# Steps 1 and 2 reordered, block 4's statistics placed sooner, and the negated mean times 1/std moved from VectorE to GpSimd

### What is the reference?

```python
norm = layernorm(x) * (1 + scale) + shift, zero where mask is off
fwd  = gelu(norm @ ssm_w1 + ssm_b1) @ ssm_w2 + ssm_b2      # exact gelu, 256 -> 256 -> 256
bwd  = the same with bwd_w1, bwd_b1, bwd_w2, bwd_b2
x    = x + gate * where(mask, fwd + bwd, 0)
ff   = layernorm(x) * (1 + scale_mlp) + shift_mlp
h    = gelu_tanh(ff @ ff_w1 + ff_b1)                       # 256 -> 512 -> 256
y    = x + gate_mlp * (h @ ff_w2 + ff_b2)
```

### What does the change do?

Every step's `neg_mean_rstd` (nmr = -mean * rstd) leaves VectorE; VectorE writes the negated mean beside the variance, and GpSimd multiplies it by rstd right behind the power. `vare` gets two buffers. Block 4's statistics and variance move from step 2 into step 1. Step 2 no longer goes through `step` on VectorE and GpSimd but is written out: the residual of block 0 and the scale rows of block 4 stand ahead of the low part of chunk 2, and the low parts of block 3's input behind it. On ScalarE the gelu of chunk 2 stands ahead of the high parts of block 3. One of the ten warm-up matmuls is gone.

```diff
--- before.py
+++ after.py
@@ -39,7 +39,7 @@
 PARTS = ((0, 2), (2, 1), (3, 1))
 HALF = KD * D
 CONDB = 8
-WARM = (6, 4)
+WARM = (6, 3)
 ONES = 32
 
 
@@ -95,8 +95,9 @@
         table = sb("table", [P, 1])
         stats = sb("stats", [P, NT, 6])
         mv = [sb(f"mv{q}", [P, NT, 2]) for q in range(2)]
+        negm = [sb(f"negm{q}", [P, NT]) for q in range(2)]
         nmr = [sb(f"nmr{q}", [P, NT]) for q in range(2)]
-        vare = sb("vare", [P, NT])
+        vare = [sb(f"vare{q}", [P, NT]) for q in range(2)]
         mhalf = sb("mhalf", [P, NT])
         rstd = [sb(f"rstd{q}", [P, NT]) for q in range(2)]
 
@@ -255,7 +256,11 @@
 
             def reciprocal_std(b, q):
                 pool.wait_ge(s_var, b + 1)
-                nc.gpsimd.tensor_tensor(rstd[q][:], vare[:], mhalf[:], ALU.pow).then_inc(s_rstd, 1)
+                nc.gpsimd.tensor_tensor(rstd[q][:], vare[q][:], mhalf[:], ALU.pow).then_inc(s_rstd, 1)
+
+            def neg_mean_rstd(b, q):
+                pool.wait_ge(s_rstd, b + 1)
+                nc.gpsimd.tensor_tensor(nmr[q][:], negm[q][:], rstd[q][:], ALU.mult).then_inc(s_nmr, 1)
 
             def add_bias(b, f, j):
 
@@ -293,6 +298,7 @@
                                     ALU.mult).then_inc(s_silu, 1)
             pool.wait_ge(s_const, 1)
             reciprocal_std(0, 0)
+            neg_mean_rstd(0, 0)
             split_lo(w1_lo[0], w1[0], w1_hi[0], 0, s_whi, 1)
             split_lo(w1_lo[0], w1[0], w1_hi[0], 1, s_whi2, 1)
             split_lo(w2_lo[0], w2[0], w2_hi[0], 0, s_whi, 2)
@@ -301,16 +307,16 @@
             split_lo(w2_lo[0], w2[0], w2_hi[0], 1, s_whi, 3)
 
 
-            def step(i, q, fprev, fnext, second=False, tail=False, split=None):
-
-
-                if not second:
-                    add_bias(i - 2, fprev[0], 1)
+            def step(i, q, fprev, fnext, tail=False, split=None):
+
+
+                add_bias(i - 2, fprev[0], 1)
                 if split:
                     for h in range(2):
                         split_lo(*split[:3], h, s_wsplit_hi, split[3] + h)
                 if not tail:
                     reciprocal_std(i + 2, q)
+                    neg_mean_rstd(i + 2, q)
                 add_bias(i - 1, fprev[1], 0)
                 if not tail:
                     add_shift(i + 2, fnext)
@@ -326,6 +332,7 @@
                                     ALU.add).then_inc(s_norm, 1)
 
             reciprocal_std(3, 1)
+            neg_mean_rstd(3, 1)
             pool.wait_ge(s_b2sum, 1)
             pool.wait_ge(s_gate, 1)
             for f in range(2):
@@ -333,9 +340,13 @@
                                         ALU.mult).then_inc(s_gateb, 1)
             pool.wait_ge(s_gateb, 2)
             add_bias(0, 0, 0)
+            reciprocal_std(4, 0)
+            neg_mean_rstd(4, 0)
             add_bias(0, 0, 1)
             add_shift(3, 0)
-            step(2, 0, (0, 0), 0, second=True)
+
+            add_bias(1, 0, 0)
+            add_shift(4, 0)
             with pool.Fori(1, PAIRS - 1) as k:
                 step(2 * k + 1, 1, (0, 0), 0)
                 step(2 * k + 2, 0, (0, 0), 0)
@@ -472,8 +483,8 @@
             gelu(2, 0, 0, 1)
             act.wait_ge(s_scaled, 1)
             normalise(4, 0, 0)
+            gelu(2, 0, 0, 2)
             n_high(3, 1)
-            gelu(2, 0, 0, 2)
             gelu(2, 0, 0, 3)
             with act.Fori(1, PAIRS - 1) as k:
                 step(2 * k + 1, 1, 0, 0)
@@ -506,18 +517,15 @@
                 if NT - 1 in tiles:
                     ins.then_inc(s_stat, 1)
 
-            def variance(b, q):
+            def variance(b, q, centred=True):
 
                 for t in range(NT):
                     ins = nc.vector.bn_aggr(mv[q][:, t, :], stats[:, t, :])
                 ins.then_inc(s_aggr, 1)
                 dve.wait_ge(s_aggr, b + 1)
-                nc.vector.tensor_scalar(vare[:], mv[q][:, :, 1], EPS, None, ALU.add).then_inc(s_var, 1)
-
-            def neg_mean_rstd(b, q):
-                dve.wait_ge(s_rstd, b + 1)
-                nc.vector.scalar_tensor_tensor(nmr[q][:], mv[q][:, :, 0], -1.0, rstd[q][:],
-                                               ALU.mult, ALU.mult).then_inc(s_nmr, 1)
+                if centred:
+                    nc.vector.tensor_scalar(negm[q][:], mv[q][:, :, 0], -1.0, None, ALU.mult)
+                nc.vector.tensor_scalar(vare[q][:], mv[q][:, :, 1], EPS, None, ALU.add).then_inc(s_var, 1)
 
             def scale_rows(b, f):
                 dve.wait_ge(s_T, b)
@@ -582,7 +590,7 @@
                 dve.wait_ge(s_adabg, 16)
                 nc.vector.tensor_tensor(gates[:], ps_o[:, 2:4, :], adabg[:], ALU.add).then_inc(s_gate, 1)
 
-            def step(i, q, fprev, fnext, second=False, last=False, tail=False):
+            def step(i, q, fprev, fnext, last=False, tail=False):
 
 
                 if not tail:
@@ -593,17 +601,12 @@
                     variance(i + 2, q)
                 residual(i - 2, fprev[0])
                 g_low(i, q, 1)
-                if not tail:
-                    neg_mean_rstd(i + 2, q)
-                if second:
-                    g_low(i, q, 2)
                 if not last:
                     n_low(i + 1, 1 - q)
                 gate_half(i - 1, fprev[1], 0)
                 if not tail:
                     scale_rows(i + 2, fnext)
-                if not second:
-                    g_low(i, q, 2)
+                g_low(i, q, 2)
                 g_low(i, q, 3)
                 gate_half(i - 1, fprev[1], 1)
 
@@ -623,7 +626,6 @@
             variance(0, 0)
 
             shift0, scale0 = embed_rows(0)
-            neg_mean_rstd(0, 0)
             dve.wait_ge(s_emb, 1)
             centre_scale(0, range(HEAD), scale0)
             dve.wait_ge(s_emb, 2)
@@ -643,7 +645,7 @@
             n_low(0, 0)
             tile_stats(1, 0, 1)
             dve.wait_ge(s_stat, 2)
-            variance(1, 1)
+            variance(1, 1, centred=False)
             dve.wait_ge(s_rows, 1)
             centre_scale(1, range(HEAD, NT), scale1[0])
             g_low(0, 0, 0)
@@ -657,7 +659,7 @@
             n_low(1, 1)
             tile_stats(2, 0, 0, tiles=(2, 3))
             dve.wait_ge(s_stat, 3)
-            variance(2, 0)
+            variance(2, 0, centred=False)
             dve.wait_ge(s_over, 1)
             dve.wait_ge(s_head, 2)
             centre_scale(2, range(HEAD), scale1[0])
@@ -669,20 +671,30 @@
             tile_stats(3, 0, 1)
             dve.wait_ge(s_stat, 4)
             g_low(1, 1, 0)
-            dve.wait_ge(s_rstd, 3)
             variance(3, 1)
             g_low(1, 1, 1)
             dve.wait_ge(s_gate, 1)
             gate_half(0, 0, 0, first=True)
             g_low(1, 1, 2)
+            tile_stats(4, 0, 0)
             g_low(1, 1, 3)
             n_low(2, 0)
-            neg_mean_rstd(3, 1)
             gate_half(0, 0, 1)
+            dve.wait_ge(s_stat, 5)
+            variance(4, 0)
             scale_rows(3, 0)
             dve.wait_ge(s_mask, 1)
             dve.wait_ge(s_rows1, 1)
-            step(2, 0, (0, 0), 0, second=True)
+
+            g_low(2, 0, 0)
+            residual(0, 0)
+            g_low(2, 0, 1)
+            gate_half(1, 0, 0)
+            scale_rows(4, 0)
+            g_low(2, 0, 2)
+            n_low(3, 1)
+            g_low(2, 0, 3)
+            gate_half(1, 0, 1)
             with dve.Fori(1, PAIRS - 1) as k:
                 step(2 * k + 1, 1, (0, 0), 0)
                 step(2 * k + 2, 0, (0, 0), 0)
```

### Where does the old version spend its time?

How to read it: one execution, slowest core, us unless ns; L and a number is a source line. 1 busy time by engine, 2 the same in 40 slices (tenths; PEclk the granted TensorE clock), 3 DMA queues, 4 the chain that set the end, 5 groups by cost and what they waited for, 6 DMA issues and landing times.

```text
span 218.7 us, 3690 instructions
## 1 busy us (share of the span) xinstructions
PE 209.1 (96%) x1322; PEld 185.4 (85%) x1322; DVE 172.5 (79%) x370; ACT 133.0 (61%) x233; POOL 112.5 (51%) x82
## 2 busy tenths in 40 slices
PE   7799999966999999999999999999999999999994
PEld 2578988855899989999889999899999999899893
DVE  6699976929979787899999799787888788554745
ACT  4379657392666749496497748494857657454600
POOL 2465393607564462947756563656474664424420
PEclk9999999997899999999999999999999999999999
DMA  6998820000000000000000000020202002020205
GB/s 196 359 404 270 269 79 0 3 1 0 0 0 3 0 3 0 0 0 0 3 0 0 0 3 0 3 99 0 96 0 96 0 10 86 0 96 0 96 3 192
DMA packets 5201, 12.96 MB, mean 59 GB/s; under 512 B 706, under 2 KB 1090, under 8 KB 5188
## 3 DMA queue, kind: packets, MB, share of 16 engines
q1 hardware_dynamic: 5042, 12.72, 16.0%
q10 hardware_dynamic: 146, 0.07, 0.1%
HBM read 8.60 MB, written 4.19 MB: 58 GB/s over the span
## 4 chain that ended last, share of the span: by engine, by line
PE 85%; DVE 6%; ACT 4%; DMA 2%; issue 1%; SPq 1%; DVEq 0%; ACTq 0%
PE ps_o L783 39%; PE ps_h L765 38%; PE ps_n L748 6%; DMA adaw<-ada_w 2%; ACT xhat L383 2%; PE ps_o L728 2%; DVE g_lo L537 1%; DVE n_lo L532 1%; ACT g_hi L431 1%; ACT ps_h L428 1%; DVE X L556 1%; PE ps_n L783 1%; DVE stats L505 1%; PE ps_h L728 1%; DVE norm L525 1%
## 5 line engine op out<-in xcount | busy, mean ns | idle before, releaser
L428 ACT ACTIVATE ps_h<-ps_h,cond 128x512 f32<-128x512 f32 x64 | 41.9, 655 | 59.8 <-PE ps_h L765 59.5
L783 PE MATMUL ps_o<-w_hi,g_hi 128*128 128x256 f32 x252 | 72.7, 289 | 1.9 <-DVE g_lo L537 1.9
L783 PE MATMUL ps_o<-w_hi,g_lo 128*128 128x256 f32 x252 | 71.8, 285 | 0.0
L783 PE MATMUL ps_o<-w_lo,g_hi 128*128 128x256 f32 x252 | 71.8, 285 | 0.0
L264 POOL TENSOR_TENSOR gated<-gated,gateb 128x512 f32<-128x512 f32 x30 | 39.7, 1324 | 58.5 <-DVE gated L544 58.3
L537 DVE TENSOR_TENSOR g_lo<-ps_h,g_hi 128x512 fp32r<-128x512 f32 x64 | 43.8, 686 | 28.2 <-ACT g_hi L431 28.0
L783 PEld LDWEIGHTS ps_o<-w_hi,g_hi 128*128 128x128 f32 x252 | 48.5, 193 | 4.2 <-issue 2.2
L765 PE MATMUL ps_h<-n_hi,w_lo 128*128 128x512 f32 x128 | 50.9, 398 | 0.0
L765 PE MATMUL ps_h<-n_hi,w_hi 128*128 128x512 f32 x128 | 50.8, 397 | 0.0
L783 PEld LDWEIGHTS ps_o<-w_lo,g_hi 128*128 128x128 f32 x252 | 48.6, 193 | 1.7
L783 PEld LDWEIGHTS ps_o<-w_hi,g_lo 128*128 128x128 f32 x252 | 48.6, 193 | 0.0
(11 more groups left out here) (71 smaller groups left out, 181.6 us busy)
## 6 DMA issues: line engine op xcount, KB each, us to landing
X<-x SPq DMA_DIRECT2D x7, 512.0 KB, 4.5
y<-X SPq DMA_DIRECT2D x7, 512.0 KB, 2.6
w<-ssm_bwd_w SPq DMA_DIRECT2D x4, 256.0 KB, 5.8
w<-ff_w SPq DMA_DIRECT2D x4, 256.0 KB, 5.8
adaw<-ada_w SPq DMA_DIRECT2D x3, 256.0 KB, 5.2
X<-x SPq DMA_DIRECT2D x2, 256.0 KB, 3.2
adaw<-ffada_w SPq DMA_DIRECT2D x1, 512.0 KB, 5.9
b2s<-b SPq DMA_DIRECT2D x1, 384.0 KB, 7.9
```

The costliest lines, as they stand in the source:

```text
L428: nc.scalar.activation(ps_h[:, c, :], ps_h[:, c, :], func, bias=b1s[:, f * HC + c:f * HC + c + 1]).then_inc(s_gelu, 1)
L783: ins = nc.tensor.matmul(dst, g[:, c, t * P:(t + 1) * P], w[:, c, :], start=(c == 0 and n == 0), stop=(c == HC - 1 and n == 2))
```

### How long did it take before?

| what | before |
|---|---|
| median of three runs | 221.57 us |
| the profiled execution's own time | 220.6 us |
| its span | 218.7 us |
| TensorE matmuls busy | 209.1 us (96%) |
| VectorE busy | 172.5 us (79%) |
| ScalarE busy | 133.0 us (61%) |
| GpSimd busy | 112.5 us (51%) |
| TensorE share of the chain that ended last | 85% |

### Faster or slower?

New time over old: 0.9729, so faster.

The kernel after takes 215.41 us (median of four runs, 214.89 to 215.71), the kernel before beside it 221.44 us (220.16 to 222.34): a ratio of 0.9729, with a 95% interval of 0.9676 to 0.9782, so 6.0 us less. The profiled execution took 215.71 us and its span is 213.9 us, against 220.6 and 218.7 us before.

What follows compares the result with a forecast made beforehand. The prediction took TensorE to bound the kernel from about 56 us on, with others holding it up at the turn from step 2 to step 3. It summed 221.57 - 5.9 + 0.4 = 216.1 us, between 215.0 and 218.3.

Steps and rivals of the forecast that it cites:

- the loss at that turn: Turn from step 2 to step 3: TensorE loses 5.5 us, plus about 0.4 us of slow clock, 5.9 us in all.
- both waits go: Turn to step 3: sooner block 4 statistics start xhat near 40 instead of 43.58 us, removing TensorE's 1.65 and 1.90 us waits.
- the price of the power on GpSimd: Block 4's power and product ahead of block 3's shift rows: shift and TensorE's transposes some 0.4 us later.
- the baseline: Time of the kernel before from which the forecast subtracts: 221.57 us.
- nothing is lost in the later steps: All other steps: nmr comes somewhat sooner or no later, and nothing there is on the path.
- The prediction's way to a slower kernel: Twelve steps: GpSimd's power and product delay shift rows, TensorE waits and loses its clock, 223 us; slower by over 0.5%: 0.04.

### Why the time was right and the reason given for it only in part

The main cause of the 6.0 us (221.44 to 215.41 us) is that TensorE no longer waits at the turn from step 2 to step 3, nor runs at a lower clock behind these waits: from the first chunk of step 3 to the second it took 8.30 us before and takes 2.82 us now. The strongest part of the change is the new order within step 2. Put alone on the kernel before, it gave 216.66 us, 4.6 us less; the sooner statistics of block 4 alone gave 217.71 us (3.6 less), and the product on GpSimd alone 219.66 us (1.6 less). Taken out of the kernel after, the order costs 1.0 us (216.45 us), the other two nothing (215.18 and 215.52 us). The gains alone add up to 9.8 us, more than there is to gain, so the parts work on the same waits and stand in for each other.

Part of each gain is the clock. With the product alone, the one execution whose clock stayed full took 217.33 us and the other six had a median of 219.7 us; with the statistics alone it was 217.43 to 217.78 us against one of 219.56. At full clock the three parts alone therefore lie close together, near 216.6, 217.6 and 217.3 us; the last figure is a single execution.

**Right: where the time was, and its size.** The prediction put the loss at that turn at 5.9 us: 5.5 us between the two chunks and 0.4 us of slow clock behind them. The trace of the kernel after gives 5.48 and 0.49 us. From the end of the second chunk on, both kernels take 162.09 us.

**Right for one wait, wrong for the other: what removes them.** The prediction said that both waits go because block 4's statistics in step 1 bring nmr, and with it xhat, almost 4 us sooner. xhat did come at 39.87 instead of 43.58 us. The sooner statistics alone also removed the first wait, 1.65 us for the low part of block 3's input, though TensorE had by then lost 0.89 us to a new wait for block 3's transposes. The second wait, 1.90 us for the low part of block 2's last chunk, was 1.91 us with the sooner statistics alone and 1.90 us with the product on GpSimd alone; both together left 1.06 us. This is the step that failed. Nor are the statistics needed: with them back in step 2, and block 4's power and product back behind the shift rows of block 3, the kernel took 215.18 us, no more than with them. And with the new order alone xhat started at 43.53 us, after the same 3.73 us of idle time on ScalarE, and TensorE's waits still fell from 3.55 to 1.30 us.

What the prediction did not look at was VectorE's queue. Before, VectorE stood for 4.34 us in front of one low part, then did a gating (0.68 us) and block 4's scale rows (1.21 us) between block 3's low parts and the low part that TensorE waited for. That last one started at 51.36 us; its input from ScalarE had been there since 48.98. With the new order alone the gating and the scale rows fill the idle time, and that low part starts at 48.98 us, as soon as its input is there. The order on ScalarE, chunk 2's gelu ahead of block 3's high parts, brought block 3's low parts forward by 1.0 us; that the two halves of the order share the gain in this way is read from the traces, and no run parts them.

**Mis-sized: the price of the power on GpSimd.** The prediction gave 0.4 us for block 3's transposes coming later, because GpSimd does block 4's power ahead of block 3's shift rows. It is 1.05 us, and TensorE's own wait there 0.95 us. The shift rows started at 39.98 instead of 38.79 us. Timeline of GpSimd in the kernel after:

```profile
36.52 1.97 POOL L259 TENSOR_TENSOR rstd<-vare,mhalf 128x4 f32<-128x4 f32 x1 [2.67 <-DVE vare L528]
38.57 0.20 POOL L263 TENSOR_TENSOR nmr<-negm,rstd 128x4 f32<-128x4 f32 x1
38.73 1.29 POOL L269 TENSOR_TENSOR gated<-gated,gateb 128x512 f32<-128x512 f32 x1
39.98 2.38 POOL L275 TENSOR_TENSOR norm<-norm,rows 128x1024 f32<-128x1024 f32 x1
```

The power took 1.97 us where it takes 1.02 us at its best, while VectorE did block 3's scale rows (36.39 to 37.62 us), and block 0's second bias and the shift rows had to follow it. That is one way to the delay and not the only one: with the product back on VectorE the power took 1.02 us, but the bias then ran from 37.40 us beside VectorE's scale rows, these took 2.26 us, and TensorE waited 0.94 us all the same. With the power behind the shift rows the wait was gone, but 0.41 us for the last low part came instead, and the time stayed at 215.42 us.

**Mis-sized the other way: the baseline.** The prediction subtracted a loss read from one profiled execution, of 220.6 us and a mean granted clock of 0.992, from a median of 221.57 us. The spans of the two profiled executions differ by 4.8 us only, the medians by 6.0 us. Of seventeen executions of the kernel before beside the experiments, ten had a mean clock of 0.984 and took 220.75 to 221.94 us; the seven with 0.992 took 220.22 to 221.30 us but for one of 222.60. The medians of the two groups are 221.42 and 220.35 us, so most executions lose about 1 us more at the lower clock than the profiled one shows. The median before lies 0.8 us above its profiled execution, and the median after 0.3 us below its own (215.71 us). These 1.1 us of gain were not in the prediction, and 0.65 us of the power's price were not either. The two errors lie on opposite sides, so it was partly luck that 216.1 us came within 0.7 us of the time measured.

**Right: nothing is lost in the later steps.** The prediction's way to a slower kernel, that the product on GpSimd in every step would push the shift rows back and make TensorE wait, did not come about: the product takes 0.20 to 0.29 us there, the part behind the turn takes 162.09 us in both kernels, and with it back on VectorE in all steps the kernel took 215.52 us, against 215.41.

### What carries over to other kernels?

When an engine's wait ends last, read the whole queue of the engine that it waits for, not only the oldest idle time upstream: a long idle stretch in front of one instruction, with work behind it whose inputs come before that instruction's own, can be filled by order alone, and here that gave 4.6 us where the whole change gives 6.0. Before crediting one part of a change, run the kernel with only that part and with all but that part: three parts that gain 1.6, 3.6 and 4.6 us alone gain 6.0 together. And look at each execution's clock before ranking the parts. A loss read from one profiled execution that ends in a lower clock belongs beside that execution's own time, since other executions can lose more.

### What did the runs show of the hardware?

**A clock that fell in some executions and not in others.** The waits given here are those of each kernel's one profiled execution. With 1.65 and 1.90 us near 50 us, all 17 executions of the kernel before beside the experiments, and the profiled one, had a mean granted clock of 0.984 or 0.992. With 0.70 and 1.90 us (the product on GpSimd alone) one execution had a clock of 1.0 and took 217.33 us, the other six 0.984 to 0.992 and 218.77 to 220.40 us. With 0.89 us near 42 and 1.91 us near 50 us (the sooner statistics alone) one of four had 0.992. With 0.93 and 1.06 us, or 0.79 and 0.51 us, none was below 0.998. What decides between executions of one kernel no run shows. Busy time of the engines from 48 to 56 us, before and then with the product alone (the columns are the length, TensorE's matmuls, its weight loads, VectorE, ScalarE, GpSimd, the granted clock, and the DMA share and rate):

```profile
48.00:56.00 8.00, 4.83 (x18) 3.98 (x19) 7.93 (x17) 2.21 (x4) 5.61 (x3) 0.79 0.00 0
```

```profile
48.00:56.00 8.00, 6.00 (x42) 5.25 (x42) 7.93 (x20) 3.50 (x6) 7.03 (x5) 1.00 0.00 0
```

The clock was down to a mean of 0.79 in this stretch before, and full in the other. Two shorter stretches of the kernel before, in the same columns, are the tile behind the second wait and the first two matmuls of the next chunk:

```profile
52.17:54.73 2.56, 2.56 (x13) 2.56 (x14) 2.52 (x8) 0.00 (x0) 2.56 (x2) 0.54 0.00 0
54.73:55.58 0.85, 0.85 (x4) 0.66 (x3) 0.82 (x5) 0.00 (x0) 0.85 (x2) 0.50 0.00 0
```

So the clock was still full in both waits (1.00 from 46 to 52 us) and at or near the lower of its two levels, 1.2 and 2.4 GHz, in the work behind them. A matmul of 512 columns took 0.63 us there instead of 0.40, and the next one started 0.42 us later instead of 0.23.

The Trainium skill, "TensorE: Matmul & The Clock Gate", section "HAM oscillation — how this bites in real kernels", describes a kernel in which TensorE waits for DMA between bursts of matmuls and each burst starts at half clock. The trace of the kernel before agrees as to the half clock behind the waits (0.50), but its waits are for VectorE, and shorter than those of that kernel.

**A small instruction on VectorE or GpSimd can last as long as its neighbour.** A product of four columns took 0.15 us on VectorE, and 1.96 us when GpSimd's shift rows ran, ending within 0.04 us of them. A power of four columns on GpSimd took 1.02 us, also beside VectorE's low part and gating, which read PSUM (at 29.57 us in the kernel before), but 1.97 us beside VectorE's scale rows, whose two inputs lie in SBUF. In the kernel after, VectorE's residual of block 0 (four instructions, 1.67 us before) took 3.78 us beside GpSimd's shift rows:

```profile
40.05 3.78 DVE L564 SCALAR_TENSOR_TENSOR X<-gated,maskf,X 128x256 f32<-128x256 f32 x4 [1.76 <-POOL gated L269]
```

The Trainium skill, "SBUF — State Buffer", section "Who interferes with whom", says that a VectorE instruction with two inputs in SBUF contends with a GpSimd instruction that reads SBUF, and that the one that issues later is blocked to the end of the other. The product that started at 40.30 us, behind the shift rows' 39.85, and ended with them agrees with it. A small instruction is therefore not cheap there: its place beside the other engine's long ones set its length.
